# Index copies of five GpSimd stages moved in front of the last indirect transfer

### Which function is being tuned?

```python
edge_index = jnp.stack([src, dst])
x = _layernorm(x + _L0_gnn_ref(x, edge_index, ...), axis=-1)   # a graph U-net of six blocks
x = _layernorm(x + _L1_gnn_ref(x, edge_index), axis=-1)        # segment sums, relu, segment sums
x = _layernorm(x + _L2_gnn_ref(x, edge_attr_64, ..., edge_index), axis=-1)  # two relation layers
x = _layernorm(x + _L3_gnn_ref(x, edge_weight, src, dst, 100000), axis=-1)  # weighted, normed sums
# each of them gathers rows and adds them up by target:
msg = jnp.where(emask[:, None], ew[:, None] * x[src], 0.0)
agg = jax.ops.segment_sum(msg, dst, num_segments=n_nodes)
```

### What was edited?

Four gather stages use a new helper, `rows_of_sums`: the first chunk's indices are copied ahead of the loop, a loop of six bodies copies the next chunk's indices in front of every chunk's fourth transfer, the seventh body stands apart and copies none behind its last chunk. The scatter stage is written the same way, with its first and its last body apart. The copies themselves, the transfers and the semaphores are those of before.

```diff
@@ -1144,16 +1144,25 @@
                 for u in range(UN):
                     gather(pool, 2 * b + m + 1, 2 * b + m + 1, kk, u, [(lambda u, t: GA[:, u, t, 0, :], TAB[m], SUMI)], False, ahead)
             unet(pool, lambda S: None, lambda b, m: table_done(pool, 2 * b + m), lambda b: stage_indices(pool, 2 * b + 1, 0, 0, [(None, None, SUMI)]), body, lambda n: None, 4)
+            def rows_of_sums(G, n_staged, ring, table):
+
+                specs = [(lambda u, t: ring[:, u, t, 0, :], table, SUMI)]
+                stage_indices(pool, G, 0, 0, specs)
+                with pool.Fori(0, BODIES - 1) as kk:
+                    for u in range(UN):
+                        gather(pool, G, n_staged, kk, u, specs, False, True)
+                for u in range(UN):
+                    gather(pool, G, n_staged, BODIES - 1, u, specs, False, False)
             barrier(pool, 8)
             table_done(pool, S_L1A)
             barrier(pool, 9)
-            edge_bodies(pool, lambda kk, u: gather(pool, G_L1A, 13, kk, u, [(lambda u, t: GA[:, u, t, 0, :], TAB[0], SUMI)]))
+            rows_of_sums(G_L1A, 13, GA, TAB[0])
             table_done(pool, S_L1B)
-            edge_bodies(pool, lambda kk, u: gather(pool, G_L1B, 14, kk, u, [(lambda u, t: GA[:, u, t, 0, :], TAB[1], SUMI)]))
+            rows_of_sums(G_L1B, 14, GA, TAB[1])
             barrier(pool, 10)
             for n in range(2):
                 table_done(pool, S_R1 + n)
-                edge_bodies(pool, lambda kk, u: gather(pool, G_R1 + n, 15 + n, kk, u, [(lambda u, t: GAW[:, u, t, 0, :], TABW[n], SUMI)]))
+                rows_of_sums(G_R1 + n, 15 + n, GAW, TABW[n])
                 barrier(pool, 11 + n)
             barrier(pool, 13)
 
@@ -1168,15 +1177,36 @@
             barrier(pool, 14)
 
 
-            def scatter(kk, u):
-                hold(pool, scattered[u], kk * 64)
-                pool.tensor_copy(IST[:, u, 0, :], OUTI[:, bass.ds((kk * UN + u) * TPC, TPC)]).then_inc(idx_staged, 1)
+            def stage_targets(kk, w):
+
+                hold(pool, scattered[w % UN], (kk + w // UN) * 64)
+                pool.tensor_copy(IST[:, w % UN, 0, :], OUTI[:, bass.ds((kk * UN + w) * TPC, TPC)]).then_inc(idx_staged, 1)
+
+            def scatter(kk, u, more):
                 hold(pool, idx_staged, 17 * ECH + kk * UN + u + 1)
                 hold(pool, scaled[0], Q_FIN * ECH + kk * UN + u + 1)
                 for t in range(TPC):
+                    if t == TPC - 1 and more:
+                        stage_targets(kk, u + 1)
                     pool.indirect_dma_start(out, bass.IndirectOffsetOnAxis(IST[:, u, 0, t:t + 1], 0), SAT[:, u, t, :], None,
                                             bounds_check=N - 1, oob_is_err=False).then_inc(scattered[u], 16)
-            edge_bodies(pool, scatter)
+            pool.tensor_copy(IST[:, 0, 0, :], OUTI[:, 0:TPC]).then_inc(idx_staged, 1)
+            for u in range(UN):
+                hold(pool, idx_staged, 17 * ECH + u + 1)
+                hold(pool, scaled[0], Q_FIN * ECH + u + 1)
+                for t in range(TPC):
+                    if t == TPC - 1:
+                        if u + 1 < UN:
+                            pool.tensor_copy(IST[:, u + 1, 0, :], OUTI[:, (u + 1) * TPC:(u + 2) * TPC]).then_inc(idx_staged, 1)
+                        else:
+                            stage_targets(0, UN)
+                    pool.indirect_dma_start(out, bass.IndirectOffsetOnAxis(IST[:, u, 0, t:t + 1], 0), SAT[:, u, t, :], None,
+                                            bounds_check=N - 1, oob_is_err=False).then_inc(scattered[u], 16)
+            with pool.Fori(1, BODIES - 1) as kk:
+                for u in range(UN):
+                    scatter(kk, u, True)
+            for u in range(UN):
+                scatter(BODIES - 1, u, u + 1 < UN)
             for u in range(UN):
                 hold(pool, scattered[u], 64 * BODIES)
             barrier(pool, 15)
```

### Where does the old version spend its time?

One profiled execution on the slowest core, in us unless ns is written; L12 is line 12 of the kernel. 1 busy time (PEld: TensorE's weight loads), 2 busy tenths in 40 slices (PEclk: granted clock), 3 DMA queues, 4 the chain that ended last, 5 costly groups with the idle time before them and its releaser, 6 DMA issues.

```text
span 8654.8 us, 123623 instructions
## 1 busy us (share of the span) xinstructions
PE 6626.7 (77%) x23020; PEld 3263.8 (38%) x23020; DVE 4545.1 (53%) x7133; ACT 3050.2 (35%) x6766; POOL 4474.5 (52%) x5110
## 2 busy tenths in 40 slices
PE   5677757743999714999999999998699767767963
PEld 1122223311433212444444444444444443345652
DVE  6623343146543376667667667543666642056652
ACT  0033322311434301444444444433334444345741
POOL 0177738721644202656568768765070567712556
PEclk9899979965999856999999999999799879977985
DMA  0144433205654205445456556543345544344531
GB/s 22 33 135 137 137 103 83 59 22 149 174 154 123 85 0 147 115 120 148 118 120 161 123 126 161 117 94 75 95 107 127 133 126 119 106 131 155 178 115 39
DMA packets 1469397, 968.22 MB, mean 112 GB/s; under 512 B 1042668, under 2 KB 1170262, under 8 KB 1468928
## 3 DMA queue, kind: packets, MB, share of 16 engines
q1 hardware_dynamic: 766360, 554.22, 23.3%
q10 hardware_dynamic: 577370, 277.38, 11.1%
q0 software_dynamic: 125440, 134.09, 8.5%
HBM read 673.85 MB, written 292.73 MB: 112 GB/s over the span
## 4 chain that ended last, share of the span: by engine, by line
PE 48%; issue 17%; POOL 17%; DVE 10%; DMA 2%; SPq 2%; ACT 1%; DVEq 1%; POOLq 1%; ACTq 0%
POOL SCR L398 12%; PE pDH L583 6%; PE pDY L594 6%; PE pY L440 5%; PE pH L431 5%; PE pH L432 4%; PE pGA L413 2%; PE pSC L583 2%; PE pA L348 2%; POOL LKR L398 2%; PE pSE L594 2%; POOL out L1177 1%; DVE SA L328 1%; PE pDH L487 1%; PE pSE L638 1%
## 5 line engine op out<-in xcount | busy, mean ns | idle before, releaser
L398 POOL DMA_INDIRECT SCR<-sums,IST x2744 | 2855.7, 1041 | 1471.1 <-issue 1319.5
L385 POOL COPY IST<-SUMI 128x4 int32 (+1 forms) x784 | 205.8, 263 | 1426.9 <-SPq L230 609.0
L452 ACT ACTIVATE sH<-pH,WED 128x512 f32<-128x512 f32 x588 | 404.2, 687 | 1344.8 <-PE pY L440 1328.6
L602 DVE SCALAR_TENSOR_TENSOR SCR<-pDY,SCR 128x512 f32<-128x512 f32 x560 | 418.1, 747 | 818.7 <-PE pDY L594 816.9
L348 PE MATMUL pA<-IDENT,SA 64*128 64x64 f32 x3528 | 448.2, 256 | 468.5 <-DVE SA L328 270.4
L457 DVE SCALAR_TENSOR_TENSOR X<-pY,WED,X 128x512 f32 (+1 forms) x588 | 439.8, 748 | 673.8 <-PE pY L440 667.9
L413 PE MATMUL pGA<-IDENT,SCR 128*128 128x128 f32 x2940 | 484.2, 291 | 337.6 <-DMA SCR<-sums,IST 251.5
L589 ACT ACTIVATE sDH<-pDH,SCR 128x512 f32<-128x512 f32 x560 | 384.9, 687 | 891.6 <-PE pDH L583 743.7
L583 PE MATMUL pDH<-SCR 128*128 128x512 f32 x1120 | 626.5, 642 | 75.4 <-DVE SCR L602 25.0
L431 PE MATMUL pH<-X,WED 128*128 (+1 forms) x1176 | 634.4, 622 | 30.2 <-ACT sGA L446 29.0
L413 PEld LDWEIGHTS pGA<-IDENT,SCR 128*128 128x128 f32 x2940 | 378.6, 150 | 728.1 <-issue 727.3
(11 more groups left out here) (277 smaller groups left out, 11573.5 us busy)
## 6 DMA issues: line engine op xcount, KB each, us to landing
SCR<-edge_factors SPq DMA_DIRECT2D x980, 128.0 KB
SCR<-dense_and_x_cols SPq DMA_DIRECT2D x394, 256.0 KB, 2.8
dense_and_x_cols<-SCR ACTq DMA_DIRECT2D x392, 256.0 KB, 2.8
sums<-SAT ACTq DMA_DIRECT2D x735, 128.0 KB
SCR<-sums SPq DMA_DIRECT2D x735, 128.0 KB
SCR<-dense_factors SPq DMA_DIRECT2D x396, 128.0 KB
SCR<-sums,IST POOLq DMA_INDIRECT x2744
SK<-keep_row SPq DMA_DIRECT2D x539, 64.0 KB
```

The source lines that it names most:

```text
L398: pool.indirect_dma_start(dest(u, t), None, table, bass.IndirectOffsetOnAxis(IST[:, u, n, t:t + 1], 0)).then_inc(rows_in[u], 16)
L452: nc.scalar.activation(sH[:, :], pH[:, :], ACT.Relu, bias=BE[:, 0:1]).then_inc(eh_relu, 1)
L602: nc.vector.scalar_tensor_tensor(out=COUT[:, h, :] if last else CX[:, h, :], in0=PDY[h][:, :], scalar=CW[:, s, 2 * P + 1:2 * P + 2], in1=C ...
```

### How fast was the old version?

| | us |
|---|---|
| median of 3 runs | 8652.56 (8652.08 to 8657.81) |
| profiled execution, its own time | 8656.69 |
| span of its profile | 8654.8 |
| PE busy | 6626.7 (77%) |
| DVE busy | 4545.1 (53%) |
| POOL busy | 4474.5 (52%) |
| ACT busy | 3050.2 (35%) |

### What happened to the run time?

The edit saved 0.63% of the run time.

The changed kernel took 8600.15 us (median, 8594.6 to 8604.73) against 8655.18 us for the kernel before, measured beside it: a ratio of 0.9937, 95% interval 0.9922 to 0.9953, 55 us less.

What follows compares the result with a forecast made beforehand. GpSimd, issuing one indirect transfer after another, was taken as the limit where the change acts; 41.8 + 12 - 2, about 52 us less, gave 8601 us, range 8590 to 8620 us.

Steps and rivals of the forecast that it cites:

- The scatter term: Scatter stage: moving the index copy ahead of a chunk's last transfer saves 0.87 us a chunk, 41.8 us over 48 chunks.
- The gather term: Four gather stages: 0.65 us at each body's late first copy (seam), six seams a stage, 15.6 us, counted as 12.
- Leaving out the first gather stage: First gather stage: also carries TensorE node work, may not be bound by GpSimd; so 12 us counted, not 15.6 us.
- The price of the code: Five unrolled last bodies and one unrolled first body: more code to fetch, 2 us allowed against the gain.
- The way to a slower kernel: Six new straight pieces each stall GpSimd 12.55 us: 75 us against 54 us, 8674 us in all; chance of slower 0.03.

### Why was the prediction right, and where a step was off?

The prediction said 8601 us, from 8590 to 8620 us; 8600.15 us was measured. That the two lie within 1 us is in part luck: the forecast gain was 52 us from a time of 8652.56 us, and the measured one was 55 us, from 8655.18 us for the kernel before in the runs beside it.

**The main cause** is GpSimd's wait for an index copy made just before. Scatter: each chunk's first transfer waited for the copy directly in front of it, and 1.03 us passed between the two. With the copy one transfer earlier the gap is 0.17 us behind the copy and 0.31 us in front of the chunk's first transfer. With the scatter part of the change alone the kernel took 8611.18 us against 8655.46 us, 44 of the 55 us. Two runs show that it is the wait and neither the place nor the code. With the copies back in their old place but filled for the chunk after the next transfers, so that those wait for a copy a chunk old, the kernel took 8599.05 us. With the unrolled code kept and the copies late and for the transfers at once, it took 8643.01 us, with a gap of 1.03 us again, as much as with the scatter stage left as it was (8643.91 us).

**The scatter term**, 0.87 us for 48 chunks or 41.8 us: right. The stage went from 307.9 to 265.8 us, 42.1 us. That it is GpSimd's stage held too: VectorE still waits 2.97 us for the scatter at a time.

**The gather term**, 12 us of the 15.6 us that 24 seams would give: close, with its parts mis-sized. With the gather part alone the kernel took 8643.91 us against 8655.46 us, 11.55 us less. From the means of the profiled executions with and without the changed gathers (four against two), the second gather stage with its follower became 5.9 us shorter, the third 3.2 and the fourth 4.0 us, where 3.9 us each had been counted; in the second and third, executions of one kind of gather code differ by up to 4.3 and 1.1 us, so only the last is sharp.

**Leaving out the first gather stage** was right, and so was the reason: that the stage carries node work on TensorE and may not be bound by GpSimd. TensorE was busy for 94.07 of the 100 us from 6400 to 6500 us before the change and for 94.05 after it, at a granted clock of 1.00, and GpSimd's transfers made up 4.3% of the chain of waits from 6248 to 6520 us in the kernel before. What the prediction did not say is that GpSimd's own part became shorter all the same: from its first copy to the end of its last transfer 262.3 us before (6248.31 to 6510.64) and 254.8 us after (6248.44 to 6503.24). But the stage behind it gathers nothing, and the next gather stage starts when TensorE has emptied a ring slot there: its first copy stood at 6761.56 us before and 6761.49 us after, and GpSimd's wait for it grew from 250.9 to 258.3 us. What GpSimd won there went into a wait.

**The price of the code**, 2 us, was an allowance that no row gave, and nothing of that size shows; without it the sum would have been 54 us. The gap in front of a stage's first transfer grew from 0.81 us to 1.15 and 1.07 us in the third and fourth gather stage, 0.6 us in both.

**The way to a slower kernel** rested on a misread row. The 12.55 us on GpSimd's queue at the end of the fourth gather stage were priced as a stall that new straight code might repeat. The instruction is the drain of the barrier behind the stage. It begins while transfers are still to run, and it ended 8.57 us behind the end of the last one in both kernels (7614.41 to 7622.98 us before, 7601.92 to 7610.49 us after). The change adds no barrier, and none of its new pieces shows such a stall. The drain is a cost all the same: it ended 1.55 us behind ScalarE's last work of the stage (7608.94 us), and SyncE, which loads for the next stage, was released by it. What it does in that time stays open.

**What this says of the idle time.** The prediction took the gap as a sum of idle time that moves as a whole, which was enough for the size. What fills it was left open. In the run with the unrolled code and late copies the chain of waits shows 0.26 us for the queue's remaining wait and count steps and 0.76 us for the preparation of the transfer, and only 0.02 us between the copy's end and the queue's next step. In a gather before the change, with one wait and a gap of 0.81 us, the chain has 0.76 us behind the count of that wait too. These shares are read from the chain; no run took a single wait out. The Trainium skill, in "GPSIMD Engine Reference", section 2.1, Instruction dispatch, says that completion "gates whatever *waits on the instruction's semaphore*" and does not hold back the next GpSimd instruction. The traces agree: a transfer that doesn't need the copy in front of it starts 0.16 to 0.17 us behind it, one that waits for it 0.81 us (gathers, one wait) or 1.03 us (scatter, two).

### What carries over to other kernels?

Where an engine issues its own transfers in a row, look at each of its waits for a thing that it made itself: let at least one transfer stand between the making and the wait, by place or by making it for a later chunk; both gave the same time here. Price it as the gap behind the copy less the gap behind a copy that the next transfer doesn't wait for, here 1.03 less 0.17 us, and count it only in stages whose end that engine sets: a stage that is followed by a longer wait on another engine gives nothing back. Before a long piece on a queue is priced as something that new code repeats, look which instruction it is and when the engine and its neighbours ended their work: here it was the drain of a barrier that both kernels have.

### What did the runs show of the hardware that was not expected?

The wait itself was cheap: the queue went on 0.02 us behind the copy's end. The cost was that a held queue can't prepare the next transfer, 0.76 us that otherwise run beside the transfer before (0.98 us long). And the queue was seen three transfers ahead of its engine: at 7598.18 us it was in the barrier's drain, with transfers still to start at 7598.48, 7599.73 and 7600.98 us.

GpSimd's drain at a barrier can be long with nothing left to do that the profile shows. At the end of the changed kernel it began behind the wait for the last scattered rows and took 8556 ns, and the span ends 0.4 us after it:

```profile
L230 POOLq DRAIN  x1: 8556/8556/8556, 8589.2 to 8589.2; - x1
```

The kernel before has the same 8556 ns at its end, from 8645.8 us. Not every drain is like this: behind the second gather stage of the kernel before it ended 2.5 us behind the last transfer (7050.25 to 7052.8 us). Neither kernel tells why.
